# Features interleaved over the partitions, and shifted characters kept in SBUF, in a fused embedding kernel

**Profiler page.** How to read it: one execution, slowest core, us unless ns; L and a number is a source line. 1 busy time by engine, 2 the same in 40 slices (tenths; PEclk the granted TensorE clock), 3 DMA queues, 4 the chain that set the end, 5 groups by cost and what they waited for, 6 DMA issues and landing times.

```text
span 1077.8 us, 14674 instructions
## 1 busy us (share of the span) xinstructions
PE 965.0 (90%) x4658; PEld 469.1 (44%) x4658; DVE 799.2 (74%) x1669; ACT 357.5 (33%) x620; POOL 372.2 (35%) x492
## 2 busy tenths in 40 slices
PE   3383689989998998999899989999999999999998
PEld 2151444534453453445344534544454544444443
DVE  6999998787778768876878687778778765555452
ACT  3673342322323232233223323332332334234210
POOL 3899597470065008202900560084019100000000
PEclk9996699999999999999999999999999999999999
DMA  9741122222232232233132222222432322422422
GB/s 269 247 130 20 19 64 59 64 59 64 59 64 58 63 86 52 60 91 75 43 79 58 63 58 63 59 62 58 97 83 43 75 59 59 111 66 60 90 67 59
DMA packets 184547, 81.39 MB, mean 76 GB/s; under 512 B 171840, under 2 KB 175040, under 8 KB 184512
## 3 DMA queue, kind: packets, MB, share of 16 engines
q1 hardware_dynamic: 184512, 80.94, 31.5%
HBM read 18.00 MB, written 20.97 MB: 36 GB/s over the span
## 4 chain that ended last, share of the span: by engine, by line
PE 45%; DVE 32%; issue 14%; ACT 6%; DMA 1%; SPq 1%; DVEq 1%; ACTq 0%
PE psB L415 8%; PE psB L416 8%; PE psB L417 8%; PE psA L399 6%; PE psA L400 6%; PE psA L401 6%; DVE s L812 4%; DVE bn L939 4%; DVE hrow L962 3%; DVE prod L804 3%; DVE prod L800 3%; PE psT L434 3%; DVE ln L920 2%; ACT z L679 2%; DVE w_lo L782 2%
## 5 line engine op out<-in xcount | busy, mean ns | idle before, releaser
L399 PE MATMUL psA<-w_hi,s_hi 128*128 128x512 f16 x640 | 248.5, 388 | 3.5 <-DVE w_lo L782 3.5
L400 PE MATMUL psA<-w_lo,s_hi 128*128 128x512 f16 x640 | 247.7, 387 | 0.0
L401 PE MATMUL psA<-w_hi,s_lo 128*128 128x512 f16 x640 | 247.6, 387 | 0.0
L415 PE MATMUL psB<-w_hi,z_hi 128*128 128x512 f16 x624 | 238.6, 382 | 6.9 <-DVE w_lo L782 6.8
L416 PE MATMUL psB<-w_lo,z_hi 128*128 128x512 f16 x624 | 238.8, 383 | 0.0
L417 PE MATMUL psB<-w_hi,z_lo 128*128 128x512 f16 x624 | 238.5, 382 | 0.0
L577 ACT ACTIVATE s_hi<-s 128x256 f16<-128x256 f32 x160 | 66.6, 416 | 302.6 <-DVE s L812 301.9
L1279 POOL TENSOR_TENSOR zg<-zp,ones 128x80 f32<-128x80 f32 x16 | 5.7, 353 | 404.8 <-PE psT L434 404.7
L819 DVE TENSOR_TENSOR s_lo<-s,s_hi 128x256 f16<-128x256 f32 x160 | 82.3, 518 | 29.5 <-ACT s_hi L577 29.5
L939 DVE BATCH_NORM_STATS2 bn<-hrow 128x6 f32<-128x512 f32 x160 | 102.4, 681 | 1.3
L606 ACT ACTIVATE ln<-mv,eps 128x1 f32<-128x1 f32 x80 | 23.8, 297 | 238.2 <-DVE mv L942 238.2
(11 more groups left out here) (204 smaller groups left out, 1354.5 us busy)
## 6 DMA issues: line engine op xcount, KB each, us to landing
out<-hrow SPq DMA_DIRECT2D x39, 512.0 KB, 3.2
tok<-in_L_attn_weight SPq DMA_DIRECT2D x8, 512.0 KB, 6.7
tok<-in_L_ffn_w_ortho SPq DMA_DIRECT2D x6, 512.0 KB, 4.4
w_hi<-in_L_ffn_base_packed SPq DMA_DIRECT2D x1, 2048.0 KB, 11.1
s<-in_L_attn_mask SPq DMA_DIRECT2D x3, 512.0 KB, 6.6
z_parts<-in_L_attn_mask SPq DMA_DIRECT2D x3, 512.0 KB, 6.4
idx<-in_x_txt SPq DMA_DIRECT2D x8, 129.0 KB, 3.2
idx<-in_x_txt SPq DMA_DIRECT2D x8, 128.0 KB, 3.2
```

Of the source, the lines that this page charges most:

```text
L399: pe.matmul(psA[:, h, :], hi, wh, start=(k == 0), stop=False)
L400: pe.matmul(psA[:, h, :], hi, wl, start=False, stop=False)
L401: mm = pe.matmul(psA[:, h, :], lo, wh, start=False, stop=(k == KT - 1))
L415: pe.matmul(psB[:, h, :], z_cols[0][:, k, :], wh, start=(k == 0), stop=False)
```

**Timings so far.**

- measured time, median of 3 runs: 1076.38 us (1076.16, 1076.38, 1079.32)
- profiled execution, span from first to last instruction: 1077.8 us
- granted TensorE clock, mean: 0.966
- TensorE busy: 965.0 us (90%)
- VectorE busy: 799.2 us (74%)
- ScalarE busy: 357.5 us (33%)
- GpSimd busy: 372.2 us (35%)
- gathers: 384 in 128 blocks

**Computes.**

```python
def _encode_trigrams(char_codebook, idx):
    chars = char_codebook[idx]
    chars_m1 = jnp.roll(chars, 1, axis=1).at[:, 0, :].set(0.0)
    chars_m2 = jnp.roll(chars, 2, axis=1).at[:, :2, :].set(0.0)
    trigrams = chars * jnp.roll(chars_m1, 1, axis=-1) * jnp.roll(chars_m2, 2, axis=-1)
    return 0.7 * trigrams + 0.3 * chars
...
hdc = _encode_trigrams(char_codebook, idx)
M = _decay_matrix(hdc.shape[1], hdc.dtype)      # 0.95 ** (t - s), rows divided by their sum
txt = jnp.einsum('ts,bsd->btd', M, hdc)
...
h = jnp.concatenate([h, txt], axis=1)           # h: 8 x 128 rows of the state-space kernel
h = h + _L0_attn_ref(_layernorm(h, axis=-1), L0_attn_weight, L0_attn_mask)
h = h + _L0_ffn_ref(_layernorm(h, axis=-1), L0_ffn_base_packed, L0_ffn_scales, L0_ffn_w_ortho)
```

**Patch.** Feature d, which was on partition d mod 128 in block d div 128, now lies on partition d div 8 in block d mod 8. A feature shifted by one is then the neighbouring block on the same partition. Per 256 steps TensorE gathers ten blocks (numbered -2 to 7) of 258 columns into two banks in turn; ScalarE copies nine of them to a ring of four in SBUF, unscaled, and VectorE takes the earlier characters from there, the character itself from PSUM. The scale moves into VectorE's product. The rows of h are written with a step of eight floats, so that they come out in the order of the reference; weight rows of layer 1 and the codebook are read with the same step, and the state-space kernel's powers change their order. The decay tile becomes one broadcast column, and the mask's block matrix shares another tile's space.

```diff
@@ -128,6 +128,8 @@
         prm = sb("prm", [P, 3, H2], F32)
         zg = sb("zg", [P, 2, LOGS, HG], F32)
         zp = sb("zp", [P, 2, LOGS, H2], F32)
+        blocks = zp[:, 0, 0:2, :].rearrange("p a b -> p (a b)")
+        decays = decay[:, 0:1].to_broadcast([P, CW])
 
         psT = ps("psT", [P, 2, HD], F32)
         psA = ps("psA", [P, 2, HD], F32)
...
@@ -377,19 +378,20 @@
                 pe.wait_ge(cols_ready, n)
                 pe.matmul(bank[:, 0, 0:KT], ones[:, :], cols, start=True, stop=True).then_inc(sum_spread, 1)
 
-            def gather(q, d, par):
-
-                n = KT * q + d
-                if d == 0:
+            def gather(q, e, par):
+
+                if e == -2:
                     pe.wait_ge(hot_ready, q + 1)
-                after(pe, prod_ready, n)
-                pe.matmul(psG[:, 0, 0:CW], cb[:, 1 + d * P:1 + (d + 1) * P], hot[par][:, 1:CW + 1],
-                          start=True, stop=True)
-                pe.matmul(psG[:, 0, CW:2 * CW], cb[:, d * P:(d + 1) * P], hot[par][:, 0:CW],
-                          start=True, stop=True).then_inc(c12_done, 1)
-                after(pe, enc_ready, n)
-                pe.matmul(psG[:, 1, 0:CW], cb[:, 2 + d * P:2 + (d + 1) * P], hot[par][:, 2:CW + 2],
-                          start=True, stop=True).then_inc(c0_done, 1)
+                if e < 0:
+                    after(pe, enc_ready, KT * q)
+                elif e < 2:
+                    pe.wait_ge(chars_ready, COPIES * q + e + 1)
+                else:
+                    pe.wait_ge(enc_ready, KT * q + e - 1)
+                    pe.wait_ge(chars_ready, COPIES * q + e + 1)
+                features = cb[:, 2 + e:2 + e + KT * (P - 1) + 1:KT]
+                pe.matmul(psG[:, e % 2, 0:CW + 2], features, hot[par][:, 0:CW + 2],
+                          start=True, stop=True).then_inc(gathered, 1)
 
             def product1(j, h, k):
 
...
@@ -402,9 +404,10 @@
                 if k == KT - 1:
                     mm.then_inc(l1_done, 1)
 
-            def layer1(q, i, j, h):
+            def layer1(q, i, j, h, between=lambda k: None):
                 after(pe, h1_ready, 2 * (i - 1) + h + 1)
                 for k in range(KT):
+                    between(k)
                     if j % 2 == 0 and h == 0:
                         pe.wait_ge(hi_ready, KT * q + k + 1)
                         pe.wait_ge(lo_ready, KT * q + k + 1)
...
@@ -437,6 +440,10 @@
                     if u % 4 == 3:
                         mm.then_inc(kmm_done, 1)
 
+            def columns_of(l, rows, k):
+
+                return rows[:, k:KT * (P - 1) + k + 1:KT] if l == 0 else rows[:, k * P:(k + 1) * P]
+
             def turn_weights(l, nat, before, product):
 
 
...
@@ -522,16 +530,25 @@
 
                 def slot(s):
                     if kind == "text":
-                        gather(q + 1, 4 * (j % 2) + s, (j // 2 + 1) % 2)
+                        par = (j // 2 + 1) % 2
+                        if s == 0 and j % 2 == 0:
+                            gather(q + 1, -2, par)
+                            gather(q + 1, -1, par)
+                        else:
+                            gather(q + 1, 4 * (j % 2) + s, par)
+
+                def late_slot(k):
+                    if k == 3 and kind == "text" and j % 2 == 0:
+                        gather(q + 1, 0, (j // 2 + 1) % 2)
 
                 first, w2_turns = (isinstance(g, int) and (g, j) == (0, n) for n in range(2))
                 second = not (first or w2_turns)
                 slot(0)
 
                 if first:
-                    layer1(0, 1, 1, 0)
+                    layer1(0, 1, 1, 0, late_slot)
                 elif second:
-                    layer1(q, i, j, 0)
+                    layer1(q, i, j, 0, late_slot)
                 if w2_turns:
                     spread_sum(1, sq8[:, :], psT)
                 slot(1)
...
@@ -565,11 +582,14 @@
 
         @block.scalar
         def _(act):
-            def gathered(n):
-
-                act.wait_ge(c12_done, n + 1)
-                after(act, prod_ready, n)
-                act.activation(c1s[:, :], psG[:, 0, 0:CW], ACT.Identity, scale=cs[:, 8:9]).then_inc(c1_ready, 1)
+            def keep_chars(q, e):
+
+                act.wait_ge(gathered, (KT + 2) * q + e + 3)
+                if e < 2:
+                    after(act, prod_ready, KT * q)
+                else:
+                    act.wait_ge(prod_ready, KT * q + e - 1)
+                act.activation(chars[:, (e + 2) % 4, :], psG[:, e % 2, 0:CW + 2], ACT.Copy).then_inc(chars_ready, 1)
 
             def high(n, par, d, made, m):
 
...
@@ -597,7 +617,7 @@
                 for half in range(2):
                     act.wait_ge(h_turned[half], 32 * (q + 1))
                 after(act, stored[j], 16 * g)
-                act.activation(hrow[j].rearrange("p (a b) -> p a b", a=KT), h_rows[0][:, :, j % 2, :], ACT.Identity,
+                act.activation(hrow[j].rearrange("p (b a) -> p a b", a=KT), h_rows[0][:, :, j % 2, :], ACT.Identity,
                                scale=rowscale[:, col:col + 1]).then_inc(hhi_ready, 1)
 
             def std(l, i):
...
@@ -655,7 +675,11 @@
                 def slot_in(s):
                     d = 4 * (j % 2) + s
                     if kind == "text":
-                        gathered(KT * (q + 1) + d)
+                        if d == 0:
+                            keep_chars(q + 1, -2)
+                            keep_chars(q + 1, -1)
+                        elif d < KT - 1:
+                            keep_chars(q + 1, d)
                     elif kind == "token":
 
                         c = 2 * (q + 1 - 2 * NB)
...
@@ -687,6 +711,8 @@
                 tile00, tile01 = (isinstance(g, int) and (g, j) == (0, n) for n in range(2))
                 if not tile00:
                     rows_high(g, q, j, i, col)
+                if kind == "text" and j % 2 == 0:
+                    keep_chars(q + 1, 0)
                 if kind != "token":
                     slot_out(0)
 
...
@@ -796,20 +822,27 @@
             def encode(q, d, par, i, between=lambda s: None):
 
                 n = KT * q + d
-                dve.wait_ge(c1_ready, n + 1)
-                dve.tensor_tensor(prod[:, :], c1s[:, :], psG[:, 0, CW:2 * CW], ALU.mult).then_inc(prod_ready, 1)
+                dve.wait_ge(chars_ready, COPIES * q + d + 2)
+                after(dve, enc_ready, n)
+                dve.scalar_tensor_tensor(out=prod[:, :], in0=chars[:, (d + 1) % 4, 1:CW + 1], scalar=cs[:, 8:9],
+                                         in1=chars[:, d % 4, 0:CW], op0=ALU.mult, op1=ALU.mult)\
+                    .then_inc(prod_ready, 1)
                 between(0)
                 dve.wait_ge(prod_ready, n + 1)
-                dve.wait_ge(c0_done, n + 1)
-                dve.scalar_tensor_tensor(out=prod[:, :], in0=prod[:, :], scalar=cs[:, 9:10], in1=psG[:, 1, 0:CW],
-                                         op0=ALU.add, op1=ALU.mult).then_inc(enc_ready, 1)
+                if d < KT - 1:
+                    dve.wait_ge(chars_ready, COPIES * q + d + 3)
+                else:
+                    dve.wait_ge(gathered, (KT + 2) * (q + 1))
+                dve.scalar_tensor_tensor(out=prod[:, :], in0=prod[:, :], scalar=cs[:, 9:10],
+                                         in1=psG[:, d % 2, 2:CW + 2], op0=ALU.add, op1=ALU.mult)\
+                    .then_inc(enc_ready, 1)
                 between(1)
                 dve.wait_ge(enc_ready, n + 1)
                 if i is not None and d % 4 == 0:
                     after(dve, l1_done, 2 * i)
                 if par == 1:
                     dve.wait_ge(scanned, n - KT + 1)
-                dve.tensor_tensor_scan(columns(par, d), decay[:, :], prod[:, :],
+                dve.tensor_tensor_scan(columns(par, d), decays, prod[:, :],
                                        0.0 if par == 0 else s32[0][:, d, CW - 1:CW],
                                        ALU.mult, ALU.add).then_inc(scanned, 1)
 
...
@@ -958,7 +992,7 @@
             def rows_low(j, i, col):
 
                 dve.wait_ge(hhi_ready, i + 1)
-                rows = hrow[j].rearrange("p (a b) -> p a b", a=KT)
+                rows = hrow[j].rearrange("p (b a) -> p a b", a=KT)
                 dve.scalar_tensor_tensor(out=rows, in0=h_rows[1][:, :, j % 2, :], scalar=rowscale[:, col:col + 1],
                                          in1=rows, op0=ALU.mult, op1=ALU.add).then_inc(hrow_ready, 1)
 
...
@@ -1291,12 +1325,12 @@
                     step(pool.tensor_tensor(dst[:, :, 1, :], dst[:, :, 1, :], scratch[:, :, 0, :],
                                             ALU.subtract if conj else ALU.add))
 
-                for l in range(LA):
-                    w = 2 ** l
+                for l in range(LY, LOGS):
+                    w = 2 ** (l - LY)
                     double(U, U[:, :, :, 0:w], U[:, :, :, w:2 * w], Ut[:, :, :, 0:w], l, w, False)
```

(4 more changed lines are left out.)

**Effect.** Change in run time: +4.8%.

The changed kernel took 1131.8 us (median of four runs, 1130.62 to 1133.77), against 1077.85 us before (median of four). The ratio is 1.048, with a 95% interval of 1.044 to 1.053: slower by about 54 us, and outside the range that was given.

The account below looks back on a forecast made before the run. VectorE was taken to pace the kernel: 5.4 us a batch of additions to its chain against 4.8 us of waiting given back, plus 0.6 us, times 7.5 about plus 4 us. Forecast 1079 us, between 1056 and 1096.

Parts of the forecast that it names:

- VectorE paces the batch: Whole batch: VectorE hardly waits for TensorE apart from the token group, and the gathers only pass its delay on.
- A gather may run two encodings ahead: TensorE ahead of the gathers: most of its waits for VectorE's product, 26.2 us in 600 us, go.
- VectorE's wait for the token group: Once a batch on VectorE: 4.8 us, bounding the gain at 36 us over about seven and a half batches.
- Row writes at every eighth float: Rows of h: ScalarE's 0.7 us more twice a batch, 1.4 us; VectorE's four row additions 0.3 us each, 1.2 us.
- The first encoding of each 256 steps comes behind the idle time: Third tile on VectorE: copy, addition and scan, 1.7 us, come behind its 3.50 us wait for ScalarE's scaling.
- The product: VectorE's product with scalar and two SBUF operands: 0.48 us instead of 0.41, 16 a batch, 1.1 us.
- Strided weight loads before the loop: Weight loads ahead of the loop, read with a step: may slightly hurt, no size given.
- the sum: VectorE's batch: 5.4 us of additions against 4.8 us given back, plus 0.6 us, times 7.5 about plus 4 us.
- faster and slower: Whole kernel: faster by over 0.3% had chance 0.40, slower by over 0.3% had 0.42, within 0.3% had 0.18.

**Why the prediction was wrong in size, and its sign partly luck.**

The main cause is the spaced row writes, each float of h 32 bytes behind the last, and the late first copy is the second: ScalarE copies block 0 to SBUF only after it has scaled the rows, and VectorE waits for that copy. With the rows written packed again the changed kernel went from 108.0 to 102.0 us a batch and took 1090.7 us; with the first copy ahead of the row scaling it took 1108.5 us; with both, 99.8 us a batch and 1073.6 us in all, 0.3% under the kernel before beside it (1076.3 us). The kernel before with spaced writes alone took 1111.1 us. Point by point:

- **VectorE paces the batch, so fewer gathers win little: borne out, though no run had fewer gathers and the old product.** With the two costs undone TensorE is busy for 939 instead of 965 us, and the batch is as long as before, 99.8 against 99.9 us, while VectorE works 1.5 us a batch more. Longer row writes by VectorE and ScalarE alone made the batch of the kernel before 4.9 us longer.
- **A gather may run two encodings ahead, so most of TensorE's waits ahead of the gathers go: wrong.** They rose from 26.2 to 70.6 us in 600 us, and with the two costs undone they were still 37.7 us in five batches, against 23.7 before. Of these 37.7 us, 23.5 lie ahead of the first two blocks of each 256 steps, whose gathers wait for the last encoding of the steps before, up to 5.7 us at a time.
- **VectorE's wait for the token group, the state-space product behind every fourth tile, 4.8 us a batch, bounds the gain: no run contradicts the bound, but the sum counted all of it as given back.** It fell to 1.5 us in the changed kernel, so 3.3 us came back. Nor is such a wait a reserve: the kernel before with spaced writes had it at 5.1 us still, and was 35 us slower.
- **Row writes at every eighth float, 2.6 us a batch: the direction was right, and this is the term that was mis-sized most.** For ScalarE 0.7 us was forecast, from a scattered write of another tile, and 1.0 measured (2154 against 1145 ns). For VectorE 0.3 us was assumed without a row to show it, and 0.8 measured (2231 against 1464 ns), four times a batch and on the pacing engine. Packing the rows again gave 6.0 us a batch.
- **The first encoding of each 256 steps comes behind the idle time, 1.7 us in the third tile: the mechanism was right, but it acts twice a batch.** The trace after has eleven such waits in 5.56 batches, 4.5 us each. In the first tile, too, ScalarE scales the rows while VectorE is ready for block 0. Making ScalarE's copy of block 0 ahead of the scaling gave 3.9 us a batch. The wait came from a semaphore and not from data: VectorE's addition reads block 0 from PSUM, and each of the ten times in five batches block and product had been there for 3.1 us or more when the addition began.
- **The product, 0.41 to 0.48 us, 1.1 us a batch: right for the product by itself, but beside GpSimd it costs more, and that was left out.** The median is 480 ns as forecast, but the mean 572 ns, as the longest products take 1435 ns: 2.5 us a batch. The trace shows where the rest comes from: 75 of the 128 products ran while no GpSimd instruction did and took 455 to 487 ns, and all 26 that took over 600 ns ran beside one. With one operand in PSUM, in the kernel before, 54 ran beside a GpSimd instruction and none took over 422 ns. The Trainium skill (SBUF — State Buffer, "Who interferes with whom") says that a VectorE instruction with two SBUF inputs contends with a GpSimd instruction that reads SBUF, and that the later one blocks; the trace agrees with that as far as these lengths go, and no run took GpSimd's work away. Not all of it is new: the scan that starts from a carried state, 1.7 us a batch shorter on average with an unchanged median, was hit less. An estimate from the traces, the time that VectorE's instructions took beyond the median of those with no GpSimd instruction beside them, gives 6.5 us a batch before, 8.0 after and 7.4 with the two costs undone, so on balance some 1.5 us of it came with the change.
- **Strided weight loads before the loop: no measurable loss.** VectorE's first reduction over a token group, which comes behind this stretch, starts 4.3 us later in the changed kernel, but with the rows packed again at 200.4 us, 0.6 us earlier than before, and with the copy moved as well at 203.6 us, 2.6 us later.

So the failing step is the sum, which set 5.4 us of costs against 4.8 us given back: plus 0.6 us a batch was forecast, plus 8.1 measured. Its row writes were mis-sized most, 2.6 us for a measured 6.0, then the late first encoding, 1.7 for 3.9, and the wait given back was 3.3 us and not 4.8. As the terms nearly cancelled, and faster and slower were given almost the same chance (0.40 and 0.42), the sign was luck as much as reading, and the range, 40 us wide, was drawn around a difference of terms each of which was uncertain by its own size.

**What to carry to other kernels.**

Find the engine whose own chain paces the loop before counting another engine's savings: 26 us less work on TensorE was worth 3 us here, with a longer product set against it, while longer row writes on VectorE and ScalarE were paid in full, 4.9 us a batch in the kernel before. A layout that saves work at one end is paid where it must be undone; cost that end with the measured duration of the same access pattern, and put the permutation, if it can be, on an engine that nobody waits for (no run here tried that). When an instruction comes to wait for a new producer, look at what else stands ahead of that producer in its engine's fixed order, and whether the instruction needs its result at all.

**What was not expected of the hardware.**

- A write of 1,024 floats with a step of 32 bytes costs ScalarE 1.9 times a packed one (2154 against 1145 ns) and a VectorE addition in place, with no GpSimd instruction beside it, 1.6 times (2.08 against 1.28 us). The Trainium skill (Advanced Engine Details and Errata, "SBUF Cachelines") says that SBUF has 16-byte lines and that touching another line with each access is penalised; the writes here do, and the trace agrees.
- TensorE's weight loads read the codebook with a step of eight f16, 16 bytes: 143 ns (median) against 98 packed, and the transposes' loads of f32 rows with a step of 32 bytes 188 against 141 ns. Neither cost the batch anything that these runs show: with both other costs undone it took 99.8 us, against 99.9.
